# More accumulators in the front of a small language-model tower, an early list of expert tiles, and regions cleared ahead of the weights

**Profile.** The page is one execution under the profiler, slowest core; times in us unless marked ns, Lnnn a source line. Parts: engine busy times, 40 slices in busy tenths (PEclk is TensorE's granted clock), DMA queues, the critical chain, the costliest instruction groups (busy, mean ns, idle before and its releaser), DMA issues.

```text
span 218.8 us, 3389 instructions
## 1 busy us (share of the span) xinstructions
PE 147.3 (67%) x769; PEld 101.4 (46%) x769; DVE 92.7 (42%) x376; ACT 85.9 (39%) x252; POOL 120.1 (55%) x183
## 2 busy tenths in 40 slices
PE   3949589898798860199061683999999999940000
PEld 1624234544564350055040332987877899930000
DVE  3500416558464595216508941243345432310164
ACT  2141344535914512260050031566656677720330
POOL 6200353644623577877576740277777777777150
PEclk9999969999859695555755587699999999985555
DMA  1799300000000010011101542334344433000576
GB/s 44 220 373 363 125 0 3 3 0 1 0 0 0 0 54 25 25 36 50 37 25 49 172 129 49 75 110 114 107 117 115 110 101 69 5 18 12 163 220 192
DMA packets 23179, 18.11 MB, mean 83 GB/s; under 512 B 3249, under 2 KB 20971, under 8 KB 23032
## 3 DMA queue, kind: packets, MB, share of 16 engines
q1 hardware_dynamic: 19448, 13.08, 20.9%
q0 software_dynamic: 2560, 4.27, 5.7%
q10 hardware_dynamic: 1152, 0.54, 0.9%
HBM read 11.42 MB, written 7.51 MB: 87 GB/s over the span
## 4 chain that ended last, share of the span: by engine, by line
PE 50%; POOL 17%; DVE 9%; issue 8%; DMA 6%; ACT 6%; SPq 1%; POOLq 1%; DVEq 0%; ACTq 0%
PE bank L986 13%; PE bank L848 12%; PE bank L976 11%; POOL slots L415 7%; POOL rs_work L249 4%; PE bank L963 3%; PE bank L915 2%; POOL parts L430 2%; DMA work_b<-parts 2%; ACT work_b L461 2%; PE bank L817 2%; PE bank L886 2%; DVE work_c L773 2%; DMA slots<-stage,slot_of 2%; DVE stats L580 1%
## 5 line engine op out<-in xcount | busy, mean ns | idle before, releaser
L430 POOL DMA_INDIRECT parts<-work_a,xt x48 | 47.2, 983 | 25.5 <-DVE work_a L756 13.0
L415 POOL DMA_INDIRECT slots<-stage,slot_of x32 | 32.1, 1003 | 12.9 <-issue 10.0
L533 ACT ACTIVATE act_hT<-bank,tile_b 128x128 f32<-128x128 f32 x96 | 30.0, 363 | 19.8 <-PE bank L976 19.6
L986 PE MATMUL bank<-w_sb,act_hT 128*128 (+1 forms) x192 | 32.8, 295 | 1.1 <-ACT act_hT L533 0.2
L986 PEld LDWEIGHTS bank<-w_sb,act_hT 128*128 128x128 f32 x192 | 26.0, 196 | 6.8 <-issue 6.4
L756 DVE TENSOR_TENSOR work_a<-bank,fb_bc 128x128 f32<-128x128 f32 x48 | 14.0, 291 | 35.6 <-PE bank L986 34.1
L848 PE MATMUL bank<-x1T,convw_sb 128*128 128x512 f32 x48 | 26.8, 714 | 1.8 <-ACT x1T L472 1.8
L247 POOL TENSOR_SCALAR rs_work<-mean_var 128x4 f32<-128x4 f32 x16 | 3.8, 235 | 38.9 <-DVE mean_var L583 38.5
L976 PE MATMUL bank<-xtT,tile_w 128*128 128x128 f32 x128 | 21.1, 291 | 0.3 <-issue 0.3
L976 PEld LDWEIGHTS bank<-xtT,tile_w 128*128 128x128 f32 x128 | 18.4, 207 | 0.5 <-issue 0.5
L848 PEld LDWEIGHTS bank<-x1T,convw_sb 128*128 128x128 f32 x48 | 10.7, 235 | 14.6 <-issue 13.4
(11 more groups left out here) (142 smaller groups left out, 230.4 us busy)
## 6 DMA issues: line engine op xcount, KB each, us to landing
xt<-slots SPq DMA_DIRECT2D x48, 66.0 KB, 1.9
w_sb<-in_L_ffn_W_dram SPq DMA_DIRECT2D x1, 2048.0 KB, 9.2
fb_bc<-in_L_ffn_b_dram SPq DMA_DIRECT2D x1, 1024.0 KB, 5.3
work_b<-parts SPq DMA_DIRECT2D x4, 256.0 KB, 4.2
work_a<-parts SPq DMA_DIRECT2D x4, 256.0 KB, 5.4
out_dram<-work_c SPq DMA_DIRECT2D x4, 256.0 KB, 2.2
parts<-work_a,xt POOLq DMA_INDIRECT x48, 2.3
slots<-zero_rows SPq DMA_DIRECT2D x9, 66.0 KB, 5.1
```

The costliest lines, as they stand in the source:

```text
L415: pool.indirect_dma_start(out=slots, out_offset=bass.IndirectOffsetOnAxis(ap=slot_of[:, g, k, s:s + 1].bitcast(U32), axis=0), in_=stage[:, ...
L430: pool.indirect_dma_start(out=parts, out_offset=bass.IndirectOffsetOnAxis(ap=xt[:, u, ROW_PLACE:ROW_PLACE + 1].bitcast(U32), axis=0), in_= ...
L533: last = act.activation(act_hT[:, b, c, :], bank[2 + b][:, c * P:(c + 1) * P], ACT.Gelu, bias=tile_b1[:, c, j:j + 1])
L986: last = pe.matmul(bank[5 + j % 2][:, 0:D], act_hT[:, b, c, :], flat(w2_sb[:, expert_of(j), c, :]), start=(c == 0), stop=(c == 1))
```

**Old kernel.**

| | before |
|---|---|
| median of 3 runs | 218.81 us (218.45 to 219.75) |
| the profiled execution: its own time, its span | 220.55 us, 218.8 us |
| busy in the span | PE 147.3, PEld 101.4, DVE 92.7, ACT 85.9, POOL 120.1 us |
| chain that ended last | PE 50%, POOL 17%, DVE 9%, issue 8%, DMA 6%, ACT 6% |
| granted TensorE clock, mean | 0.807 of full |
| last row scatter into `slots` issued, first and last tile store issued | 128.19, 139.69, about 199.6 us into the span |

**Computes.**

```python
x = emb[ids] + pos                            # 16 x 128 tokens, width 128
x = layer_norm(x, g1, b1)
a, g = split(conv1d(x, conv_w, taps=3) + conv_b)
h = layer_norm(a * sigmoid(g) + x, g2, b2)
xa = layer_norm(h)                            # no weights
s_q, s_k, s_v = spike(xa @ Wq.T, .25), spike(xa @ Wk.T, .25), spike(xa @ Wv.T, .3)
h = h + ((where(causal, NEG_INF, s_q @ s_k.T) > .1) @ s_v)
xf = layer_norm(h)
w, idx = top_k(softmax(xf @ Wr + br), 2);  w = w / w.sum(-1)
y = xf + sum_e combine[:, e] * (gelu(xf @ W1[e] + b1[e]) @ W2[e] + b2[e])
out = h + y
```

**Patch.**

- The lookup of the four groups goes to four accumulators (banks 0, 1, 6, 7) and no longer waits for the group before; q and k wait separately; `STAGES` is new.
- The second norm is applied by VectorE from the accumulator (subtract mean, times g2; then times 1/std, plus b2) and the third by VectorE as well; GpSimd's multiplication by g2 and two of its four small operations per norm go (for norms two to four). The router multiplies h1 itself by centred weights, and its logits are scaled by 1/std afterwards.
- The whole buffer `slots` (34,944 rows of 528 bytes, 18.45 MB) is filled with the "nowhere" row by three transfers at the start, ahead of the expert weights on the same queue. The 16 transfers behind the regions' ends and the one of the dummy rows are gone. The first row scatter waits for the fill.
- Of the 32 full tiles the nine that are full after three groups whatever the fourth brings are listed after the third group, and loaded once the rows of those groups have landed. The rest is listed behind the fourth group.
- The warm-up of TensorE has 12 matmuls in place of 24 and stands ahead of the wait for the list; `h1 + xf` and the weights of the sum move into the loop over the tiles.

```diff
+    EARLY_GROUPS = GROUPS - 1
+    EARLY = -(-(TOPK * EARLY_GROUPS * N - EXPERTS * (P - 1)) // P)
+    LATE = FULL - EARLY
     TILES = FULL + EXPERTS
...
+    ZROWS, ZDMAS = 7, 3
+    assert SLOTS % (ZDMAS * ZROWS * P) == 0
...
-        WARM = 24
+        WARM = 12
...
-        STAGES = dict(weights=(9.0, 9.1, 9.2, 9.3), x0=(6.0, 17.4, 32.6, 48.8), stats0=(8.3, 19.7, 34.9, 52.1), rsqrt0=(9.8, 21.2, 36.4, 53.6),
...
-                      rank=(65.6, 77.9, 92.3, 107.1), slot=(69.0, 78.7, 94.9, 107.8),
-                      scatter2=(70.3, 85.1, 104.6, 108.7), scatter1=(72.9, 87.7, 95.8, 113.8),
-                      scatter0=(76.6, 90.2, 99.5, 116.4), scatter3=(92.8, 80.2, 102.1, 111.3))
+        STAGES = dict(x0=(5.2, 8.9, 11.1, 13.9), weights=(7.3, 7.4, 7.5, 7.6), stats0=(7.5, 11.2, 13.4, 16.2),
...
+                      copy=(53.6, 67.4, 80.7, 92.5), rank=(54.4, 69.5, 81.8, 91.5), slot=(55.6, 70.6, 82.7, 92.4),
+                      scatter0=(56.7, 71.7, 83.8, 95.5), scatter1=(59.2, 74.2, 87.9, 98.1),
+                      scatter2=(64.8, 78.3, 90.4, 100.7), scatter3=(68.9, 80.9, 93.0, 103.2),
+                      early_tiles=(85.4, 85.5, 85.6, 85.7))
...
+        def scale_only(pool, link, at):
+
+            v, rstd = rs_work[:, 0, at, :], rs_work[:, 8, at, :]
+            link(pool.tensor_scalar(v, mean_var[:, at, :, 1], LN_EPS, None, ALU.add))
+            return pool.tensor_tensor(rstd, v, minus_half[:], ALU.pow)
+
+        X0_BANK = (0, 1, 6, 7)
...
+                if j in (0, EARLY):
+                    eng.wait_ge(table_ready, 1 + (j >= EARLY))
...
+            sp.wait_ge(zero_tile, 1)
+            fill = slots.rearrange("(c p r) w -> p c (r w)", p=P, r=ZROWS)
+            chunks = SLOTS // (ZDMAS * ZROWS * P)
+            for i in range(ZDMAS):
+                sp.dma_start(fill[:, i * chunks:(i + 1) * chunks, :],
+                             zero_rows[:].rearrange("p r w -> p (r w)").unsqueeze(1)
+                             .broadcast_to([P, chunks, ZROWS * ROW])).then_inc(zeros_out, 16)
+            sp.dma_start(fb1_rows[:], fb1).then_inc(fb_in, 16)
             sp.dma_start(w1_sb[:], W1.rearrange("e d h -> d e h")).then_inc(w1_in, 16)
             sp.dma_start(w2_sb[:], W2.rearrange("e (c p) d -> p e c d", p=P)).then_inc(w2_in, 16)
-            sp.dma_start(fb1_rows[:], fb1).then_inc(fb_in, 16)
             sp.dma_start(fb2_bc[:].rearrange("p e d -> p (e d)"),
                          fb2.rearrange("e d -> (e d)").partition_broadcast(P)).then_inc(fb_in, 16)
-            sp.wait_ge(consts_ready, 2)
-            sp.dma_start(slots[DUMMY:DUMMY + P, :], zero_rows[:]).then_inc(dummy_out, 16)
-
-            sp.wait_ge(count_ready, 1)
-            for e in range(EXPERTS // 2):
-                zero_fill(sp, e)
-
-
-            sp.wait_ge(table_ready, 1)
-            sp.wait_ge(dummy_out, 16)
+
             for j in range(TILES):
                 u = j % U
+                if j in (0, EARLY):
+                    sp.wait_ge(table_ready, 1 + (j >= EARLY))
                 if j < FULL:
                     row = sp.value_load(tile_row[0:1, j:j + 1], min_val=0, max_val=DUMMY)
                 else:
                     row = sp.value_load(tail_row[0:1, j - FULL:j - FULL + 1], min_val=0, max_val=DUMMY - P)
                 if j == 0:
-                    sp.wait_ge(rows_out, 16 * TOPK * SEQS)
-                if j == FULL:
-                    sp.wait_ge(zeros_out, 16 * EXPERTS)
+                    sp.wait_ge(early_rows_out, 16 * TOPK * EARLY_GROUPS * GS)
+                if j == EARLY:
+                    sp.wait_ge(late_rows_out, 16 * TOPK * GS)
...
-            def scale_g2(g):
-                if g == 0:
-                    pool.wait_ge(gb2_in, 32)
-                for half in range(0, GS, GS // 2):
-                    pool.wait_ge(normed[1], GS * g + half + GS // 2)
-                    last = pool.tensor_tensor(
-                        by_seq(work["scaled"][:, g, :])[:, half:half + GS // 2, :],
-                        by_seq(work["zhat"][:, g, :])[:, half:half + GS // 2, :],
-                        g2_bc[:].unsqueeze(1).broadcast_to([P, GS // 2, D]), ALU.mult)
-                last.then_inc(scaled_ready, 1)
-
-            def scatter_rows(s, g):
-                pool.wait_ge(staged, g + 1)
-                pool.wait_ge(slots_ready, g + 1)
-                for k in range(TOPK):
+            def scatter_rows(part, g):
+
+                k, half = part // 2, part % 2
+                if g == 0 and part == 0:
+                    pool.wait_ge(zeros_out, 16 * ZDMAS)
+                if k == 0:
+                    pool.wait_ge(h1_normed, GS * (g + 1))
+                    pool.wait_ge(slots_ready, g + 1)
+                else:
+                    pool.wait_ge(staged, g + 1)
+                landed = early_rows_out if g < EARLY_GROUPS else late_rows_out
+                for s in range(half * GS // 2, (half + 1) * GS // 2):
                     pool.indirect_dma_start(
                         out=slots, out_offset=bass.IndirectOffsetOnAxis(
                             ap=slot_of[:, g, k, s:s + 1].bitcast(U32), axis=0),
-                        in_=stage[:, k, g, s, :], in_offset=None).then_inc(rows_out, 16)
-
-            scatter_of = {f"scatter{s}": partial(scatter_rows, s) for s in range(GS)}
-            front(rsqrt0=scale_and_shift(0), rsqrt1=scale_and_shift(1), rsqrt2=scale_and_shift(2),
-                  rsqrt3=scale_and_shift(3), scale=scale_g2, **scatter_of)
+                        in_=stage[:, k, g, s, :], in_offset=None).then_inc(landed, 16)
...
+            def centre_z(g):
+
+                if g == 0:
+                    dve.wait_ge(gb2_in, 32)
+                dve.wait_ge(stats_ready[1], g + 1)
+                for s in range(GS):
+                    last = dve.scalar_tensor_tensor(
+                        out=blocks(work["centred"][:, g, :], s), in0=blocks(bank[0], s),
+                        scalar=mean_var[:, GROUPS + g, s, 0:1], in1=g2_bc[:], op0=ALU.subtract, op1=ALU.mult)
+                last.then_inc(z_centred, 1)
 
             def make_h0(g):
-                dve.wait_ge(scaled_ready, g + 1)
-                dve.tensor_tensor(by_seq(h0[:, g, :]), by_seq(work["scaled"][:, g, :]),
-                                  b2_bc[:].unsqueeze(1).broadcast_to([P, GS, D]), ALU.add).then_inc(h0_ready, 1)
+                dve.wait_ge(z_centred, g + 1)
+                dve.wait_ge(ln_ready[1], g + 1)
+                for s in range(GS):
+                    last = dve.scalar_tensor_tensor(
+                        out=blocks(h0[:, g, :], s), in0=blocks(work["centred"][:, g, :], s),
+                        scalar=rs_work[:, 8, GROUPS + g, s:s + 1], in1=b2_bc[:], op0=ALU.mult, op1=ALU.add)
+                last.then_inc(h0_ready, 1)
...
+            def norm_h0(g):
+                dve.wait_ge(ln_ready[2], g + 1)
+                at = 2 * GROUPS + g
+                for s in range(GS):
+                    dve.tensor_scalar(blocks(work["xa"][:, g, :], s), blocks(h0[:, g, :], s),
+                                      mean_var[:, at, s, 0:1], rs_work[:, 8, at, s:s + 1], ALU.subtract,
+                                      ALU.mult).then_inc(h0_normed, 1)
...
+                scaled = [mark(dve.scalar_tensor_tensor(
+                    out=logits[:, g * GS + s, :], in0=bank[7][:, s * EXPERTS:(s + 1) * EXPERTS],
+                    scalar=rs_work[:, 8, at, s:s + 1], in1=br_bc[:], op0=ALU.mult, op1=ALU.add)) for s in range(GS)]
...
+            def list_tiles(late, tiles):
+
+                at, n = tiles.start, tiles.stop - tiles.start
+                every = [P, n, EXPERTS]
+                upto, skip = tiles_upto[:, late, :], skip_rows[:, late, :]
+                link(dve.tensor_tensor(done_before[:, tiles, :], tile_id[:, 0:n].unsqueeze(2).broadcast_to(every),
+                                       upto.unsqueeze(1).broadcast_to(every), ALU.is_ge))
+                product = mark(dve.tensor_tensor(skipped[:, tiles, :], done_before[:, tiles, :],
+                                                 skip.unsqueeze(1).broadcast_to(every), ALU.mult))
+                listed = mark(dve.tensor_reduce(tile_expert[:, tiles], done_before[:, tiles, :], AX_X, ALU.add))
+                dve.wait_ge(dve_chain, product)
+                link(dve.tensor_reduce(tile_skip[:, tiles], skipped[:, tiles, :], AX_X, ALU.add))
+                dve.wait_ge(dve_chain, listed)
+                dve.tensor_scalar(tile_onehot[:, tiles], tile_expert[0:EXPERTS, tiles], part_id[0:EXPERTS, :], None,
+                                  ALU.is_equal).then_inc(onehot_tile, 1)
+                dve.tensor_scalar(tile_w[:, tiles], tile_expert[:, tiles], float(EXPERTS - 1), None, ALU.min)
+
+            def early_tiles(g):
+
+                if g != EARLY_GROUPS - 1:
+                    return
+                dve.wait_ge(count_psum, 1)
+                full_tiles(0)
```

(155 more changed lines are left out.)

264 lines of the change are left out of this document (132 added, 132 removed).

**Forecast.** GpSimd's row scatters and tile stores were taken to bound the kernel: first store at 115 us + 60.9 of stores + 18.3 to the end = 194 us, with a little lost on TensorE 195 us, range 188 to 207.

**Effect.** The edit saved 10.9% of the run time.

Ten runs each: 198.95 us (195.09 to 200.35) against 219.99 us (218.45 to 223.27); the ratio is 0.8907, with a 95% interval of 0.8838 to 0.8976 (what the ratios compare is said at the end of this section). The profiled execution took 197.92 us, its span is 196.2 us (before 220.55 and 218.8).

The account below looks back on a forecast made before the run.

Parts of the forecast that it names:

- GpSimd paces the tile phase, and the change only moves its start: Tile phase: 48 GpSimd stores, 1.27 us apiece, set the pace, not TensorE; the change moves their start without shortening them.
- its tail: From the end of the tile stores to the end of the span: 18.3 us that the change leaves alone.
- First scatter near 60 us, last ending near 112 us: Row scatters: overlapping groups let the first start near 60 us, not 75.36; the last of 32 ends near 112 us.
- GpSimd's share of the norms as load between the scatters: Row scatters: some 10 us of norms still owed by GpSimd, added to 41 us for the 32 scatters.
- The early tiles remove most of the wait before the first store: Start of tile phase: nine early tiles, processed while last rows land, remove most of GpSimd's 10.54 us wait.
- the reason given for not putting it earlier: First store at 115 us: VectorE starts tiles only after the late list and makes sum's weights behind the first copy.
- The strongest way to the other side: Fill at 373 GB/s ends about 59 us; at 230, near 88, gain gone; at 200, kernel about 232 us.
- The sum: Whole kernel: first store at 115, plus 60.9 of stores, plus 18.3 after them, gives 194 us; 195 us forecast.
- a TensorE that runs close to GpSimd's pace: Tile phase: a little time lost on TensorE, taking the forecast from 194 to 195 us.

**Why the prediction was right, and where its terms were off.**

The main cause of the gain is that GpSimd, whose 32 row scatters and 48 tile stores pace the second half of the kernel, starts both streams earlier: the first row scatter at 62.1 in place of 75.4 us (13.3 us), and the first tile store 1.3 us behind the last row scatter in place of 10.6 us (9.3 us). The streams themselves changed little: the scatters took 53.8 and then 52.3 us, the stores 62.2 and then 63.5 us. The span fell from 218.8 to 196.2 us.

- **GpSimd paces the tile phase, and the change only moves its start.** Right. After the change TensorE began its last product at 170.1 us, with seven stores still to come. The stores took 62.2 us before and 62.9 to 64.1 us in all variants, whenever they began, and 16.5 to 17.7 us followed. The prediction took a store of 199.57 us for the last; the last one begins at 200.86 us. So its stores were 1.3 us too short (60.9) and its tail 1.3 us too long (18.3), which cancels in the sum: that is luck, or rather one misread mark in two terms.
- **First scatter near 60 us, last ending near 112 us.** 62.1 and 114.5 us. The reason given, that the groups overlap, was right but thin. With the lookups put in single file, only by their place in the queues, the first scatter fell back to 70.4 us (ratio to the kernel before 0.940); with the wait for one accumulator as well, to 74.2 us (0.954, where the whole change has 0.891). Four accumulators let TensorE work 26.4 of the 27 us between 15 and 42 us, which feeds VectorE early, and VectorE is what the first scatter waits for: it is busy 19.25 of the last 20 us before it. With the multiplication by g2 alone back on GpSimd, 1.41 us a group, the first scatter came 6.4 us later (0.924). The prediction counted GpSimd's share of the norms as load between the scatters and did not see it as a stop in the chain of every group.

The traces show where the time up to the first row scatter goes (us; busy time and waits of VectorE; mean granted clock of TensorE from 22 us on, as a share of full):

| kernel | first row scatter | VectorE busy | VectorE waits | clock |
|---|---|---|---|---|
| before | 75.4 | 34.5 | 40.4 | 0.88 |
| changed | 62.1 | 38.4 | 23.0 | 1.00 |
| lookups late in the queues | 70.4 | 38.4 | 31.0 | 0.96 |
| the same, one accumulator | 74.2 | 38.4 | 35.0 | 0.97 |
| g2 on GpSimd | 68.5 | 38.8 | 28.9 | 0.96 |
| all four parts undone | 81.2 | 38.8 | 41.7 | 0.86 |

Among the variants the work of VectorE is the same, and the first scatter moves with its waits: 8.0, 12.0, 5.9 and 18.7 us more of them, 8.3, 12.1, 6.4 and 19.1 us later. Against the kernel before, the change has 17.4 us less of waits and 3.9 us more of work, which comes to 13.5 us against the 13.3 measured.

- **These two parts together are more than the 13.3 us.** 12.1 and 6.4 us are 18.5. With both undone, together with the early load and the fill, the first scatter stood at 81.2 us, 5.9 us later than in the kernel before. Of these, 4.3 us are work that VectorE has ahead of it in the new program, and 1.3 us are waits. Which part of the change brings that work wasn't tested.
- **TensorE's clock was not in the prediction.** The granted clock up to the first scatter was at full (2.4 GHz) from 22 us on in the changed kernel, and at half (1.2 GHz) for some 13 us in the one before (an estimate from its mean of 0.88 over 53.4 us); the two rows below show where. In the kernel before TensorE had been busy for 1.3 us of the four from 24 us on, and the clock in the four after that was 0.57 of full; in the changed kernel it was busy for all four of the first stretch. The 48 matmuls of the convolution took 26.8 us before and 22.0 us after. So a part of the 13.3 us comes by way of the clock; no run separates how much.

The rows of the two pages, the granted clock in tenths of full in 40 slices, before (5.5 us a slice) and after (4.9 us):

```profile
PEclk9999969999859695555755587699999999985555
PEclk9999999999999795555558559999999999955555
```

- **The early tiles remove most of the wait before the first store.** Right: 1.3 us in place of 10.6, and with the load of tile 0 made to wait for all rows again 9.5 us, a span of 204.1 in place of 196.2 us. The first store stood at 115.7 us, forecast 115. But the reason given for not putting it earlier, that VectorE makes the sum's weights behind the first copy, was a misreading of the code: they are spread over tiles 12 to 20. The other one holds: VectorE's first copy comes at 106.6 us, behind the late list. The store waits for a tile loaded at 106.1 us to pass through matmuls.
- **The strongest way to the other side, a slow fill of 18.45 MB.** It did not come. It was issued from 7.2 us on; the last transfer was issued at 12.0 us and none took over 44.9 us to land, so the fill was done by 56.9 us: 49.7 us at most, forecast 49.5. (Its slices show about 400 GB/s where 373 was assumed; over the whole of 49.7 us it is 371.) The first scatter waited for VectorE until 62.1 us, and without the fill it stood at 62.10 us. That such writes would run at the rate of the weight loads was an assumption, as the prediction says itself: no row of the kernel before showed it. The Trainium skill, "DMA: Bandwidth & Descriptors", section "Where 436 GB/s comes from", puts the HBM limit of one core at about 358 GB/s and says that between HBM and SBUF "the HBM side (~358) binds"; the 394 to 412 GB/s of slices 3 to 11 lie above that, in a program on one core, and the measurement decides. At 358 GB/s, an estimate by that page, the fill would take 51.5 us and so end near 59 us, still ahead of the first scatter.
- **What the fill bought was missed.** The prediction treated it as a risk alone. The 16 fills behind the regions' ends stood on the queues of SyncE and ScalarE where, before, they hid behind the last row scatters (issued from 119.7 to 127.9 us, the last scatter at 128.2). In the new kernel with its early tiles they no longer hide: put back, they moved the load of tile 0 from 106.1 to 112.2 us and lengthened the span by 5.8 us (0.928). So without the fill at the start the early tiles leave a gap of 7.6 us in place of 1.3; the two gains are not independent.
- **The sum.** 195 us was forecast, 198.95 us is the median and 195.09 us the lowest run. The forecast adds up a span, 194 us, and the profiled span is 196.2 us: 0.7 us more at the first store and 1.3 us more in the stores and the tail together. The device time of that execution is 1.7 us longer than its span (1.75 us in the kernel before), which the sum left out. For "a TensorE that runs close to GpSimd's pace" it put 1 us; GpSimd waited 8.3 us in 19 pieces for VectorE's bias add during the stores, but only little of that is more than its issue time.

The lines of that last point, the waits of GpSimd between 115 and 180 us after the change (us in total, times, longest):

```profile
POOL parts L456 <- issue: 8.8, 29, 0.3
POOL parts L456 <- DVE work_a L832: 8.3, 19, 1.3
```

Every store pays 0.3 us of issue anyway. Beyond that and the first gap of 1.3 us, 1.6 us are left, in five stores: the second and third, and three from 133.7 to 136.9 us, beside which VectorE makes the sum's weights (131.5 to 136.9 us). So VectorE's own work has a share in this term, and not TensorE alone. Without the first gap the waits come to 15.8 us; before they came to 12.5 + 13.0 - 10.5 = 15.0 us. With 0.4 us more in the DMAs themselves this makes 1.2 of the 1.3 us by which the stores are longer.

**What to carry to other kernels.**

Mark the first and last instruction of the stream that paces each phase, and write the span as a sum of streams and gaps: here a change of many pieces came down to two terms. In this kernel each engine's fixed program order made a group's first result wait for other groups' work, so the four accumulators paid off by letting TensorE run ahead, and a hop of 1.4 us to another engine, three times ahead of the first scatter, cost 6.4 us. Add up busy time and waits of the engine that the stream waits for: here that told which part of a delay was waiting and which was work. When a gap is closed, look at what was hidden in it: transfers that were free there move onto the path, and have to be done elsewhere first.

**What the runs showed of the hardware.**

- 18.45 MB written to DRAM in three transfers from a small SBUF tile read again and again took at most 49.7 us, with 394 to 412 GB/s in slices 3 to 11 of the page (the expert weights follow on the same queue from 37 us on), while four engines worked. The first row scatter stood at the same time with it and without it (62.11 and 62.10 us), the last at 113.49 and 113.61 us.
- An indirect DMA of 128 rows took GpSimd 1.0 us in the mean (0.95 to 1.0 us for most, up to 1.5 us for the first) and 0.3 us of issue: 32 scatters with the norms between them took 52.3 to 53.8 us in all eight kernels, 48 stores 62.2 to 64.1 us.
- In the five kernels whose first row scatter came later than in the changed one, TensorE's granted clock had a mean of 0.86 to 0.97 of full from 22 us to that scatter; in the changed kernel, and in the two that left its front alone, 1.00.
